# Decoder layer on one core: relus ahead of a copy, first packings on another queue, cross scores over three banks, self score pairs one step earlier

**Profiler page.** The page is one execution under the profiler, slowest core; times in us unless marked ns, Lnnn a source line. Parts: engine busy times, 40 slices in busy tenths (PEclk is TensorE's granted clock), DMA queues, the critical chain, the costliest instruction groups (busy, mean ns, idle before and its releaser), DMA issues.

```text
span 2411.0 us, 54557 instructions
## 1 busy us (share of the span) xinstructions
PE 2168.9 (90%) x18572; PEld 1891.9 (78%) x18572; DVE 1485.9 (62%) x4548; ACT 1130.3 (47%) x2568; POOL 687.4 (29%) x847
## 2 busy tenths in 40 slices
PE   7998689999999989999999999989999999989987
PEld 6887578777888877787888777778787887877876
DVE  4454456666666666666666666666666666666654
ACT  5554344444444454444444444444444444454442
POOL 2000222223333333332333333322233333332231
PEclk9999899999999999999999999999999999999999
DMA  8988333332233233333323333333332233333310
GB/s 257 289 282 216 62 67 71 71 70 56 56 60 67 42 70 70 70 70 70 61 54 57 69 48 61 70 70 70 70 65 55 56 66 58 51 70 70 70 40 10
DMA packets 205155, 196.57 MB, mean 82 GB/s; under 512 B 50130, under 2 KB 184306, under 8 KB 205042
## 3 DMA queue, kind: packets, MB, share of 16 engines
q1 hardware_dynamic: 186676, 179.15, 34.4%
q10 hardware_dynamic: 18432, 16.79, 4.3%
HBM read 69.37 MB, written 58.87 MB: 53 GB/s over the span
## 4 chain that ended last, share of the span: by engine, by line
PE 62%; DVE 10%; ACT 10%; issue 7%; DMA 4%; ACTq 3%; POOL 2%; SPq 1%; DVEq 1%; POOLq 0%
PE ps L1341 10%; PE ps L1163 8%; PE ps L1203 6%; PE ps L1204 6%; PE ps L1309 4%; PE ps L1172 4%; DMA q<-q 3%; PE ps L1325 3%; PE ps L1144 3%; PE ps L1113 2%; PE ps L1254 2%; ACT probs L632 2%; ACT p2r L607 2%; PE ps L1214 2%; PE ps L1127 2%
## 5 line engine op out<-in xcount | busy, mean ns | idle before, releaser
L1203 PE MATMUL ps<-r_h,w 128*128 128x256 f16 x2048 | 466.2, 275 | 0.6 <-DVE r_l L824 0.5
L1204 PE MATMUL ps<-r_l,w 128*128 128x256 f16 x2048 | 464.1, 274 | 0.0
L838 DVE CUSTOM_DVE_ANT_0 junk<-ps,causal 128x128 bf16<-128x128 f32 (+1 forms) x1024 | 329.3, 355 | 142.8 <-PE ps L1228 140.1
L481 POOL TENSOR_SCALAR_AFFINE_SELECT probs<-probs 128x512 f32<-128x512 f32 x256 | 164.1, 641 | 507.4 <-ACT probs L632 505.9
L570 ACT ACTIVATE r_h<-ps 128x512 f16<-128x512 f32 x256 | 153.2, 599 | 278.0 <-PE ps L1204 185.7
L607 ACT ACTIVATE p2r<-ps,low 128x77 f32<-128x77 f32 x1024 | 247.5, 343 | 60.8 <-DVE low L877 59.4
L495 POOL TENSOR_TENSOR p<-p2r,inv 128x308 f32<-128x308 f32 x256 | 195.0, 780 | 250.8 <-DVE inv L888 248.2
L632 ACT ACTIVATE probs<-ps 128x768 f32<-128x768 f32 x256 | 203.8, 810 | 124.6 <-PE ps L1239 82.7
L824 DVE SCALAR_TENSOR_TENSOR r_l<-ps,r_h 128x512 f16<-128x512 f32 x256 | 175.9, 688 | 129.2 <-ACT r_h L570 126.0
L505 POOL TENSOR_SCALAR var_eps<-mv 128x2 f32<-128x2 f32 x96 | 21.0, 219 | 762.7 <-DVE mv L813 762.7
L1341 PE MATMUL ps<-vo_h,p2t 128*128 128x256 f32 (+1 forms) x1280 | 234.3, 290 | 2.5 <-DVE p2t L895 2.4
(11 more groups left out here) (145 smaller groups left out, 4936.0 us busy)
## 6 DMA issues: line engine op xcount, KB each, us to landing
vo_scratch<-vo_out SPq DMA_DIRECT2D x80, 448.0 KB, 4.2
vo<-vo_scratch SPq DMA_DIRECT2D x64, 512.0 KB
q_st<-p2t SPq DMA_DIRECT2D x192, 128.0 KB
k_bd<-p2t SPq DMA_DIRECT2D x192, 128.0 KB, 8.1
q<-q ACTq DMA_DIRECT2D x128, 128.0 KB, 2.5
k_bd<-k_scratch SPq DMA_DIRECT2D x64, 154.0 KB, 3.5
x_in<-in_x SPq DMA_DIRECT2D x32, 256.0 KB, 2.7
out<-y SPq DMA_DIRECT2D x32, 256.0 KB, 2.5
```

The source lines that it names most:

```text
L481: pool.affine_select(out=diag, in_=diag, compare_op=ALU.is_ge, fill=0.0, base=0, pattern=[[0, 2], [0, 2], [1, P]], channel_multiplier=-1). ...
L838: dve.tensor_tensor_reduce(out=junk[:, e, b * P:b * P + width], in0=ps[:, bank + b, e * width:(e + 1) * width], in1=causal[:, (1 - b) * P: ...
L1203: pe.matmul(dst, w1[:, kk, m * P:(m + 1) * P], r0_h[:, kk, :], start=kk == 0, stop=False)
L1204: last = pe.matmul(dst, w1[:, kk, m * P:(m + 1) * P], r0_l[:, kk, :], start=False, stop=kk == KF - 1)
```

**Old kernel.**

- median of 3 runs: 2411.65 us (2410.71 to 2413.64)
- profiled execution, its time: 2413.05 us
- its span: 2411.0 us
- TensorE (PE) busy: 2168.9 us, 90% of the span
- VectorE (DVE) busy: 1485.9 us, 62%
- ScalarE (ACT) busy: 1130.3 us, 47%
- GpSimd (POOL) busy: 687.4 us, 29%
- granted TensorE clock, mean: 0.977

**Reference program.**

```python
x = _layernorm(x + attn(x))            # causal self-attention, 16 heads of 16
x = _layernorm(x + xattn(x, ctx))      # cross-attention, 16 heads of 64, 77 keys
x = _layernorm(x + ffn(x))             # 512 -> 1024 -> 1024 -> 256, weights +1/-1

def ffn(x):
    h = concatenate([x, -x], -1)
    h = relu(s0 * (h @ sign(k0))) * 2
    h = relu(s1 * (h @ sign(k1))) * 2
    return s2 * (h @ sign(k2))
```

**Patch.** Seven things, in four groups.

1. On ScalarE `relu` of unit 1 of layer 0 stands ahead of the copy of the second half of the self output, and that of unit 2 ahead of the high part of the first half. VectorE has `relu_low` of unit 1 ahead of `self_output(i, 0)`.
2. The two DMAs that pack the first half are issued by SyncE, behind its maxima and ahead of the query stacks. Those of the second half stay on ScalarE.
3. The cross scores use banks 4, 5 and 1 in turn. Scores of t wait for the exponentials of t - 3 where they waited for those of t - 2. The first use of bank 1 waits for unit 1 of layer 1, and the first cross transposes, which also use bank 1, wait for the exponentials of t = 5.
4. Score pairs and maxima move up: `next_scores(1)` stands ahead of the first cross queries, pair 7 ahead of `scores_by_key(i, 2)`, and the maxima of pair 6 stand in the iteration before. Layer 1 is spread anew: 8 quarters ahead of the projection where there were 7, 8 between it and the transposes of x1 where there were 7, 2 behind these as before, none among the cross scores (1 before), 2 behind the first cross transposes (3 before).

```diff
@@ helper
+        def score_bank(t):
+            return (4, 5, 1)[t % 3]
@@ sync, attention
                 stack_max(i, 1)
+                sp.wait_ge(a_o, nth(i, 2, 1))
+                sp.dma_start(s_c[:, 0, :], o_raw[1::2, 0:2, :]).then_inc(s_packed[0], 16)
+                sp.dma_start(o_c[:, 0, :], o_raw[0::2, 0:2, :]).then_inc(o_packed[0], 16)
@@ scalar, cross_exp (vector, cross_low and tensor, cross_scores alike)
-                    last = act.activation(p2r[:, t % 4, j, :], ps[:, 4 + t % 2, j * SK:(j + 1) * SK], ACT.Exp,
+                    last = act.activation(p2r[:, t % 4, j, :], ps[:, score_bank(t), j * SK:(j + 1) * SK], ACT.Exp,
@@ scalar, self_output
-                act.wait_ge(a_o, nth(i, 2, m + 1))
-                act.dma_start(s_c[:, m, :], o_raw[1::2, 2 * m:2 * m + 2, :]).then_inc(s_packed[m], 16)
-                act.dma_start(o_c[:, m, :], o_raw[0::2, 2 * m:2 * m + 2, :]).then_inc(o_packed[m], 16)
+                if m == 1:
+                    act.wait_ge(a_o, nth(i, 2, 2))
+                    act.dma_start(s_c[:, 1, :], o_raw[1::2, 2:4, :]).then_inc(s_packed[1], 16)
+                    act.dma_start(o_c[:, 1, :], o_raw[0::2, 2:4, :]).then_inc(o_packed[1], 16)
@@ scalar, attention
                     relu(0, r0_h, pe_z0, a_r0, f, 0)
+                    relu(1, r0_h, pe_z0, a_r0, f, 1)
                 self_output(i, 1)
                 if not first:
-                    relu(1, r0_h, pe_z0, a_r0, f, 1)
+                    relu(0, r0_h, pe_z0, a_r0, f, 2)
                 self_output_high(i, 0)
                 if not first:
-                    relu(0, r0_h, pe_z0, a_r0, f, 2)
                     relu(1, r0_h, pe_z0, a_r0, f, 3)
@@ vector, attention
                 if not first:
-                    self_max(i, 6)
                     self_max(i, 7)
...
                     relu_low(0, r0_h, r0_l, a_r0, d_r0, f, 0)
+                    relu_low(1, r0_h, r0_l, a_r0, d_r0, f, 1)
                 self_output(i, 0)
                 if not first:
-                    relu_low(1, r0_h, r0_l, a_r0, d_r0, f, 1)
                     relu_low(0, r0_h, r0_l, a_r0, d_r0, f, 2)
...
                 cross_low(i, 1)
+                if more:
+                    self_max(i + 1, 2)
...
-                    if t in (2, 5) and more:
-                        self_max(i + 1, 2 + t // 4)
+                    if t == 4 and more:
+                        self_max(i + 1, 3)
...
                 layer_norm_apply(1, x2, x2, d_x2, i)
+                if more:
+                    self_max(i + 1, 6)
@@ tensor, cross_scores and cross_transposes
-                if t >= 2:
-                    pe.wait_ge(a_e2, nth(i, KX, t - 1))
+                if t == 2 and f is not None:
+                    pe.wait_ge(d_r1, nth(f, 4, 2))
+                if t >= 3:
+                    pe.wait_ge(a_e2, nth(i, KX, t - 2))
...
+                if unit == 0:
+                    pe.wait_ge(a_e2, nth(i, KX, 6))
@@ tensor, attention
-            Z_PJ, Z_LN, Z_XT = 7, 14, 16
+            Z_PJ, Z_LN, Z_XT = 8, 16, 18
...
-                scores_by_key(i, 2)
                 if f is not None:
                     scores_by_query(i, 7)
+                scores_by_key(i, 2)
...
+                next_scores(1)
                 cross_queries(i, 0)
-                next_scores(1)
                 cross_queries(i, 1)
-                cross_scores(i, 0)
-                cross_scores(i, 1)
+                cross_scores(i, 0, f)
+                cross_scores(i, 1, f)
+                next_scores(2)
                 cross_queries(i, 2)
-                next_scores(2)
-                cross_scores(i, 2)
-                cross_scores(i, 3)
+                cross_scores(i, 2, f)
+                cross_scores(i, 3, f)
                 cross_queries(i, 3)
-                cross_scores(i, 4)
-                layer1_until(f, 16, 17)
-                cross_scores(i, 5)
                 next_scores(3)
-                cross_scores(i, 6)
-                cross_scores(i, 7)
+                cross_scores(i, 4, f)
+                cross_scores(i, 5, f)
+                cross_scores(i, 6, f)
+                cross_scores(i, 7, f)
                 cross_transposes(i, 0, 0)
                 cross_transposes(i, 0, 1)
-                layer1_until(f, 17, 20)
+                layer1_until(f, Z_XT, 20)
...
-                layer1_until(f, 24, 27)
+                layer1_until(f, 24, 26)
                 next_scores(5)
-                layer1_until(f, 27, 32)
+                layer1_until(f, 26, 30)
                 next_scores(6)
+                layer1_until(f, 30, 32)
```

More of the change, by code:

```diff
@@ L876, in cross_low @@
                 dve.wait_ge(pe_s2, nth(i, KX, t + 1))
-                dve.tensor_reduce(low2[:, t, :], ps[:, 4 + t % 2, 0:4 * SK].rearrange("p (j k) -> p j k", j=4),
+                dve.tensor_reduce(low2[:, t, :], ps[:, score_bank(t), 0:4 * SK].rearrange("p (j k) -> p j k", j=4),
                                   AX_X, ALU.min).then_inc(d_m2, 1)
@@ L1300, in cross_queries, with cross_scores @@
                 last.then_inc(pe_q2, 1)
-            def cross_scores(i, t):
+            def cross_scores(i, t, f):
                 if t % 2 == 0:
                     pe.wait_ge(a_q2, nth(i, 4, t // 2 + 1))
-                if t >= 2:
-                    pe.wait_ge(a_e2, nth(i, KX, t - 1))
+                if t == 2 and f is not None:
+                    pe.wait_ge(d_r1, nth(f, 4, 2))
+                if t >= 3:
+                    pe.wait_ge(a_e2, nth(i, KX, t - 2))
                 for b in range(TB):
-                    last = pe.matmul(ps[:, 4 + t % 2, b * 2 * SK:(b + 1) * 2 * SK], q2[:, t, b * P:(b + 1) * P],
+                    last = pe.matmul(ps[:, score_bank(t), b * 2 * SK:(b + 1) * 2 * SK], q2[:, t, b * P:(b + 1) * P],
                                      k2_bd[:, t, :], start=True, stop=True)
```

**Effect.** About level: a run takes 0.33% less time than it did.

The changed kernel takes 2403.78 us (median of 20 runs, 2399.22 to 2412.53), the kernel before 2411.68 us in as many: a ratio of 0.9967, 95% interval 0.9959 to 0.9975. It is faster by 7.9 us, or 0.3%. The prediction was 2315 us, with a range of 2270 to 2370.

The account below looks back on a forecast made before the run. The prediction took TensorE to bound the loop. Its terms, 1.3 + 0.4 + 0.5 + 0.8 + 0.2 = 3.2 us an iteration, about 97 us over some 30 iterations, gave 2315 us, range 2270 to 2370.

Parts of the forecast that it names:

- The low relu of unit 1 ahead of the copy: Layer 0: TensorE's wait for VectorE's low relu, 2.6 us an iteration, goes; most becomes a wait before the projection.
- 1.3 us from an earlier second packing: Before the projection: first packing's issues off ScalarE, values' GpSimd wait goes, projection starts 1.3 us earlier on average.
- 0.9 us from two moved quarters of layer 1: One more quarter fills the wait before the projection, 0.4 us; another covers the wait for x1, 0.5 us.
- 0.8 us from the third bank: Cross scores: of 1.1 us an iteration waiting for exponentials, three banks were to save about 0.8 us.
- 0.2 us from earlier maxima: VectorE's maxima of self pairs, moved earlier: a gain of 0.2 us an iteration.
- The clock: Before the projection: packing lands later, TensorE idles over 3 us, clock halves in more iterations, 2425 us; slower had 0.05.

**Why the prediction was wrong.**

97 us less were forecast and 7.9 us less measured, 0.3%, far outside the range of 2270 to 2370 us. The main cause is VectorE's order in cross-attention, which the prediction counted as a gain of 0.2 us an iteration. The change puts the four maxima of self pair 3 ahead of the minima of cross tile t = 5. The exponentials of t = 5 wait for these minima, and the first cross transposes, which share bank 1 with them since the cross scores use a third bank, wait for the exponentials. With nothing but these maxima one step later the kernel took 2352.3 us where the whole change takes 2403.8. The wait of the transposes went from 38.6 to 5.3 us in all. Of the 51.5 us, 29 are the 0.94 us that each undisturbed iteration (one without a stretch at half of TensorE's clock) loses there, and 22, worked out from the traces, are stretches of half clock, which 2 of 25 iterations held instead of 12. The 37 us that 2352.3 still lies above the forecast are in the other steps.

Point by point, in us of an iteration at full clock:

- **The low relu of unit 1 ahead of the copy.** That its wait (82.2 us in all) would go, and that most of it would turn up ahead of the projection, was right: there the wait went from 18.0 to 74.6 us.
- **1.3 us from an earlier second packing.** About right: from the scores by key to the projection it is 1.12 us less in undisturbed iterations and 1.7 us less in the others. 0.78 of the 1.12 us came up to the last values, whose wait for GpSimd, which the forecast had go, fell from 26.4 to 6.8 us in all; the other 0.34 us came behind them and were in no term of the sum. With the relus and the first packings alone, nothing else changed, the kernel took 2392.6 us, 20.5 below the kernel before and below the whole change.
- **0.9 us from two moved quarters of layer 1.** This step was mis-sized. Filling a wait with work saves no time where it is done; it saves time where the work is taken away, if TensorE sets the pace there. The stretch between the projection and the transposes of x1 stayed at 5.53 us, and the quarter ahead of the projection only filled part of a wait whose end the packing sets. The quarters came out of cross-attention. There, with two banks and the maxima of pair 3 in their old place, that stage took 16.35 us, against 16.97 before: 0.62 us. Against the kernel with the relus and first packings alone (17.16 us) it is 0.81 us. The pairs of self scores and the maxima of pair 2 had moved up there too, and no run moved the quarters alone, so how much of this is theirs is not shown.
- **0.8 us from the third bank.** Mis-sized too: 0.34 us. Taken back, the stage takes 16.35 us instead of 16.01. The sum counted the wait of the cross scores (35.2 us), which halved (36.5 us with two banks, 16.7 with three), but part of it only moved: the transposes then waited 5.3 us that they had not waited with two banks, and the cross outputs 13.0 us instead of 8.4.
- **0.2 us from earlier maxima.** This step had the wrong sign, and it is the one that failed most; the sum gave no row for it. The maxima of pair 3 cost 0.92 us in the stage (16.01 to 16.92). VectorE was busy 62% of the span, but at that place each of its instructions is a link of the chain. No run had these maxima early with two banks, so that they cost as much without the shared bank is not shown. At the end of the iteration the new order of pairs and quarters added 0.49 us. 0.16 of it came back up to the next last values (17.26 us from the scores by key, against 17.42 with the old order), and 0.17 went again up to the projection (10.32 against 10.15). Neither of two ways to take back half of that order helped: the maxima of pair 6 behind the last low relu cost 12 us more, all quarters ahead of pair 6 10 us more; the two together were not run.
- **The clock.** The prediction named it as the way to a slower kernel and left its cost in the ordinary case as it was. The waiting of over 3 us that it tied to this did not come (2.2 us), nor did the packing land later than before (6.4 against 6.9 us from issue to landing), and yet the clock cost more. In every second iteration or so TensorE runs 3.4 us at the lower of its levels, 1.2 GHz, after it stood more than 2 us (one of the 12 after the change held a second such stretch, right behind the 1.24 us wait of the transposes). Before, that stretch lay between the wait for the low relu and the projection. The second self output was not ready then anyway: undisturbed iterations waited 0.70 us for it, those with the stretch not at all, and they were 0.59 us longer. After, the stretch lies behind the projection and makes the iteration 1.71 us longer. With the relus and first packings alone, where 7 quarters and not 8 follow the projection, it was 1.16 us; what makes up the difference was not separated. With 13 and 12 of 25 iterations the clock costs 0.31 and 0.82 us on average: 0.5 us an iteration, 16 us in all, taken from the gain.

The measured terms, in the order of the points above, add up: 1.12 + 0.62 + 0.34 - 0.92 - 0.49 = 0.67, against 0.70 us measured at full clock. As they are differences of the same stages, this shows that no stage was left out and not that each share has its right cause. Less 0.51 for the clock it is 0.2 us, and over 31 iterations 6 us, of 7.9 measured.

What sets the projection's start is the landing of the second packing. In the changed kernel its two transfers land 5.2 and 6.4 us after their issue (medians), while SyncE's twelve transfers of query and key stacks are under way. Nor is this new: before, they landed after 5.8 and 6.9 us. With these cut to an eighth of their bytes both landed after 2.1 and 2.2 us (medians), the wait fell from 74.6 to 16.6 us and the kernel took 2330.1 us. With the 1.75 us reciprocal of that half almost removed instead, it took 2402.0 us, as if nothing had changed, since the product behind it then waits 58.0 us in all for the second transfer. The Trainium skill, "DMA: Bandwidth & Descriptors", section "Queues, rings and completion order", says that each DMA engine takes turns between the queues that have work for it, packet by packet; by that rule a transfer on a queue of its own still waits among another queue's packets, and the measured 6.4 us beside the whole stacks, against 2.2 us beside the short ones, agrees.

What stays open is which waits let the clock fall. A wait of 2.2 us ahead of the projection was followed by a half-clock stretch in 12 of 25 iterations of 65.7 us, and in 2 of 25 once the iteration was 64.8 us, with the same wait there but with the 1.24 us of the transposes gone. Three further kernels without the transposes' long wait, with undisturbed iterations of 65.05 to 65.10 us, had 3 or 4 of 25; the one with the relus and first packings alone, also without it, at 65.45 us and with 2.5 us ahead of the projection, had 17. That the length of the iteration decides where such a wait falls would fit, but no run held the waits and moved only that. Nor does it take a wait of 2 us: with the short stacks 10 of 25 iterations held such a stretch behind waits of 0.5 and 1.24 us in cross-attention. The Trainium skill, "TensorE: Matmul & The Clock Gate", section "What's actually happening", has the gate watch activity in windows that run freely and do not start anew with the kernel; the two traces agree in so far as the same wait has different consequences.

**What to carry to other kernels.**

Filling a wait with moved work counts only in the stage that gives the work away, so read there what ends last before you add it to the sum. Here the stage that received a quarter kept its 5.53 us. An engine at 62% is no place to drop an extra microsecond unseen: see in the timeline which instruction stands behind the new one, and who waits for that. And when a long wait is to go, look for the next chain that ends there, down to the landing of its DMA beside other traffic, and ask whether the slack that hid a slow clock goes with it.

**What the runs showed of the hardware.**

- Two packing transfers of 128 KB each on a queue of their own landed after 2.1 and 2.2 us (medians) when the stacks on SyncE's queue moved 16 KB a transfer, and after 5.2 and 6.4 us beside twelve stack transfers of 128 KB each. The DMA share between issue and landing was 0.36 and 1.17 in one iteration of each.
- The half-clock stretches follow a wait only sometimes. With 0.94 us less in each iteration 2 of 25 iterations held one instead of 12, which was worth 22 us beside the 29 us of the shorter iterations.
- A half-clock stretch of 3.4 us made an iteration 0.59 us longer where a 0.70 us wait stood behind it, and 1.71 us longer behind the projection of the changed kernel.
